# Last layer norm in groups of 4, 8, 8, 8 and 4 tiles, with hand-made statistics and eleven of sixteen residual adds on GpSimd

## The chip, the core and the metric

The kernel runs on one core of one Trainium2 chip. The core has five engines with an instruction queue each, which wait for one another by semaphores: PE (TensorE, matrix products), DVE (VectorE), ACT (ScalarE), POOL (GpSimd) and SP (SyncE, which here issues transfers). The metric is the device time of one execution in microseconds (us). A trace of one execution shows every instruction; its *span* runs from the first instruction to the last.

## What is computed

The input is 16 x 256 tokens of 128 features, all in 32-bit floats. Two blocks follow each other, each between two layer norms and with a residual add:

```python
x = x + _layernorm(attention(_layernorm(x)))
x = x + _layernorm(mixture_of_experts(_layernorm(x)))

def _layernorm(x, axis=-1, eps=1e-05):
    m = jnp.mean(x, axis=axis, keepdims=True)
    v = jnp.var(x, axis=axis, keepdims=True)
    return (x - m) / jnp.sqrt(v + eps)
```

Attention is causal, with batch normalised projections and low-rank weight updates. The mixture has 16 experts, each of which picks its 512 highest scoring tokens, and a shared expert for all tokens; the results of the experts are added up per token. The change concerns only the last line of the second block: the layer norm of the mixture's result and the add of `x`.

## The kernel before

The 4096 tokens are 32 tiles (`NT`) of 128 tokens (one for each partition) by 128 features. `x_sb` holds them all on the chip from the first block to the end, tile after tile. The mixture's result is gathered in a table in the chip's main memory (`ffn_sum` in the trace): the shared expert's part is stored there, and the experts' outputs are added to it by indirect transfers that POOL issues (L584). When the last of them has landed, the last stage begins. In it the 32 tiles are worked through in 8 groups (`NG`) of 4 tiles:

- **SP** loads the sums, one transfer of 256 KB for each group (L421), into the memory of `xT`, which is named `acc_sb` here. Four are under way at a time: load g waits until load g-4 has landed. Then it stores `x_sb` to the output, one transfer a group (L425), each when both add semaphores (`fin_ready_pool`, `fin_ready_dve`) have counted that group.
- **DVE** runs `last_norm` for group after group: four `bn_stats` (L1493), which make for each tile six numbers, the count, mean and count times variance of its even and its odd elements; a wait for its own results; four `bn_aggr` (L1498), which make mean and variance of them; `last_shift` of the group before (L1509), which makes -mean times the reciprocal root; the variance plus epsilon (`veps`, L1502), on which POOL waits; and `last_add` of the group two before (L1515), a residual add of 2 tiles at once. `last_shift` waits for POOL's power.
- **POOL** runs `last`: for each group the power -1/2 of 4 columns, a `tensor_tensor` with `neg_half` (L607), and then the residual add of the other 2 tiles of the group before (L613), when ACT has normalised them.
- **ACT** normalises each tile in place, 4 instructions a group (L1096), with scale `rstd` and bias `shiftm`, when the shift of the group is there.

The buffers `stat`, `mv`, `veps`, `rstd` and `shiftm` are double: group g uses half g % 2. What decides the order is the order of each engine's instructions as written, with counts on semaphores between engines. DVE works on group g+1's statistics ahead of group g's shift:

```python
                for i in range(4):
                    nc.vector.bn_aggr(mv[:, k, i, :], stat[:, k, i, :]).then_inc(fin_step, 1)
                if not isinstance(g, int) or g >= 1:
                    last_shift(g - 1, 1 - k)
                dve.wait_ge(fin_step, 8 * (g + 1))
                nc.vector.tensor_scalar(veps[:, k, :], mv[:, k, :, 1], EPS, None, ALU.add).then_inc(fin_var, 1)
                if not isinstance(g, int) or g >= 2:
                    last_add(g - 2)
```

The first groups are written out, the others stand in loops (`Fori`, `pipeline`) on DVE, POOL and ACT. Two other places of the kernel look alike and serve as places to read from: the first layer norm (`stats`, with the shift at L1137 and the power at L463), in which POOL does no adds, and the attention stage, in which POOL subtracts and multiplies (L511, L516) while DVE adds with two operands on the chip (L1224). The power of the batch norm (L469) has 3 columns, and small DVE instructions on 3 columns stand around it (L1171, L1173).

Of the kernel before, what the change touches and what calls it, by code (L numbers as in the profile page):

```python
# [9 lines left out]
ALU = mybir.AluOpType  # L10
# [37 lines left out]
def build(nc, x, low_rank_in, attn_w_in, ffn_w_in, w_experts, out):  # L48
# [29 lines left out]
    with ExitStack() as ctx:  # L78
# [19 lines left out]
        neg_half = sb("neg_half", [P, 4])  # L98
# [63 lines left out]
        rstd2 = sb("rstd2", [P, 2, 4])  # L162
        xr = sb("xr", [P, 2, 2, D])
# [175 lines left out]

        def normed(g, i, width):  # L340
            return xn[:, ds(g, 1), i, 0:width].rearrange("p a d -> p (a d)")
# [5 lines left out]
        def _(sp):  # L347
# [74 lines left out]
            for g in range(NG):  # L422
                sp.wait_ge(fin_ready_pool, g + 1)
                sp.wait_ge(fin_ready_dve, g + 1)
                sp.dma_start(out_v[:, 4 * g:4 * g + 4, :], x_sb[:, 4 * g:4 * g + 4, :]).then_inc(stored, 16)  # L425
# [4 lines left out]
        def _(pool):  # L430
# [26 lines left out]
            def first(h, k):  # L457
                if s := stage(h, k, 0, NG):
                    g = s[0]
                    pool.wait_ge(ln1_var, g + 1)  # L460

                    need(pool, ln1_done_act, 2 * (g - 1))
                    nc.gpsimd.tensor_tensor(rstd[:, k, :], veps[:, k, :], neg_half[:, :],  # L463
                                            ALU.pow).then_inc(ln1_rstd, 1)
# [40 lines left out]
            def body(h, k):  # L505
# [13 lines left out]
                if s := stage(h, k, 2, B + 2):  # L519
# [12 lines left out]
                    nc.gpsimd.tensor_tensor(rstd2[:, kk, :], veps2[:, kk, :], neg_half[:, :],  # L532
# [68 lines left out]
            def last(h, k):  # L601
                if s := stage(h, k, 0, NG):
                    g, _, kk = s
                    pool.wait_ge(fin_var, g + 1)

                    need(pool, fin_normed, 4 * (g - 1))
                    nc.gpsimd.tensor_tensor(rstd[:, kk, :], veps[:, kk, :], neg_half[:, :],  # L607
                                            ALU.pow).then_inc(fin_pow, 1)
                if s := stage(h, k, 1, NG):
                    g = s[0]  # L610
                    pool.wait_ge(fin_normed, 4 * g + 2)
                    t = ds(4 * g, 2)
                    nc.gpsimd.tensor_tensor(x_sb[:, t, :], x_sb[:, t, :], acc_sb[:, t, :],  # L613
                                            ALU.add).then_inc(fin_ready_pool, 1)

            pipeline(pool, last, NG + 1, 2, NG)
# [312 lines left out]
        def _(act):  # L929
# [161 lines left out]
            def last_norm(h, k):  # L1091
                g, _, kk = stage(h, k, 0, NG)
                act.wait_ge(fin_shift, g + 1)
                for i in range(4):
                    v = acc_sb[:, ds(4 * g + i, 1), :].rearrange("p a d -> p (a d)")
                    nc.scalar.activation(v, v, ACT.Identity, bias=shiftm[:, kk, i:i + 1],  # L1096
                                         scale=rstd[:, kk, i:i + 1]).then_inc(fin_normed, 1)

            pipeline(act, last_norm, NG, 2, NG)
# [3 lines left out]
        def _(dve):  # L1103
# [384 lines left out]
            def last_norm(h, j):  # L1488
                g = 4 * h + j
                k = j % 2  # L1490
                dve.wait_ge(sum_loaded[j], 16 * (h + 1))
                for i in range(4):
                    nc.vector.bn_stats(stat[:, k, i, :],  # L1493
                                       acc_sb[:, ds(4 * g + i, 1), :].rearrange("p a d -> p (a d)")).then_inc(fin_step, 1)
                dve.wait_ge(fin_step, 8 * g + 4)
                dve.sem_inc(dve_waited, 1)  # L1496
                for i in range(4):
                    nc.vector.bn_aggr(mv[:, k, i, :], stat[:, k, i, :]).then_inc(fin_step, 1)  # L1498
                if not isinstance(g, int) or g >= 1:
                    last_shift(g - 1, 1 - k)  # L1500
                dve.wait_ge(fin_step, 8 * (g + 1))
                nc.vector.tensor_scalar(veps[:, k, :], mv[:, k, :, 1], EPS, None, ALU.add).then_inc(fin_var, 1)  # L1502
                if not isinstance(g, int) or g >= 2:
                    last_add(g - 2)

            def last_shift(g, k):
                dve.wait_ge(fin_pow, g + 1)
                need(dve, fin_normed, 4 * (g - 1))
                nc.vector.scalar_tensor_tensor(out=shiftm[:, k, :], in0=mv[:, k, :, 0], scalar=-1.0, in1=rstd[:, k, :],  # L1509
                                               op0=ALU.mult, op1=ALU.mult).then_inc(fin_shift, 1)  # L1510

            def last_add(g):
                dve.wait_ge(fin_normed, 4 * g + 4)
                t = ds(4 * g + 2, 2)
                nc.vector.tensor_tensor(x_sb[:, t, :], x_sb[:, t, :], acc_sb[:, t, :], ALU.add).then_inc(fin_ready_dve, 1)  # L1515

            for g in range(4):
                last_norm(0, g)
            with dve.Fori(1, NG // 4) as h:
                for j in range(4):  # L1520
                    last_norm(h, j)
            last_shift(NG - 1, (NG - 1) % 2)
            last_add(NG - 2)
            last_add(NG - 1)

# [33 lines left out]
```

## Time and profile before

| | |
|---|---|
| time, median of 3 runs | 428.46 us (428.13 to 428.79) |
| span of the profiled execution (its own time is not listed beside it) | 425.7 us |
| first `bn_stats` of the last stage | 403.35 us |
| end of the last residual add | 422.51 us |
| busy in the span: PE, DVE, ACT, POOL | 308.6, 255.1, 165.0, 265.5 us |

Times of day in the trace are counted from the start of the span. The last stage is some 25 us at the end, in which PE has nothing to do. A row of the timeline gives start, duration, engine, line, operation, and what the instruction writes and reads; in square brackets stands how long its engine was idle before it and what ended that. Instructions of one engine overlap a little: the next one starts before the end of the one before.

### The profile page before, as it was taken

How to read it: one execution, taken by the hardware profiler on the slowest of the kernel's cores; microseconds unless marked ns; L12 is line 12 of the kernel's file. 1: busy time of each engine (PE TensorE's matmuls, PEld its weight loads, DVE VectorE, ACT ScalarE, POOL GpSimd, SP SyncE). 2: the span in 40 equal slices, each digit the busy share in tenths (PEclk: the TensorE clock that was granted, in tenths of full speed). 3: DMA queues.
4: the chain of work that ended last, by engine and by line, in shares of the span. 5: the costliest groups of instructions: out<-in, count | busy, mean ns of one | idle time of the engine just before them, and what ended most of it. 6: DMA issues, size and time to landing. Idle time of an engine off the chain costs nothing. (4 is left out here: it accounts for less than half of the span.)

```text
span 425.7 us, 6851 instructions
## 1 busy us (share of the span) xinstructions
PE 308.6 (73%) x1811; PEld 213.8 (50%) x1811; DVE 255.1 (60%) x828; ACT 165.0 (39%) x396; POOL 265.5 (62%) x282
## 2 busy tenths in 40 slices
PE   3979999873778888369997889696996788890000
PEld 1967888863445544236665556254572455460000
DVE  4844898887798888727775546264463455230094
ACT  2735877752433434124442333232332223210065
POOL 4436565567133332274887878877788888666475
PEclk9998999985699999759999989699798999696555
DMA  8500133222321010143555445555355434322474
GB/s 236 190 26 27 51 111 111 81 82 74 63 25 50 26 50 25 32 131 88 138 162 120 76 88 110 120 116 122 47 110 120 115 69 67 32 26 25 93 202 124
DMA packets 50348, 37.91 MB, mean 89 GB/s; under 512 B 12112, under 2 KB 44880, under 8 KB 50320
## 3 DMA queue, kind: packets, MB, share of 16 engines
q1 hardware_dynamic: 38688, 27.79, 21.7%
q0 software_dynamic: 11264, 8.92, 15.1%
q10 hardware_dynamic: 368, 0.86, 0.7%
q8 instruction: 12, 0.20, 0.2%
q14 instruction: 16, 0.13, 0.1%
HBM read 22.62 MB, written 10.75 MB: 78 GB/s over the span
## 5 line engine op out<-in xcount | busy, mean ns | idle before, releaser
L584 POOL DMA_INDIRECT ffn_sum<-eo,idx_out x64 | 101.1, 1580 | 26.5 <-issue 18.3
L562 POOL DMA_INDIRECT xg<-token_table,idx_in x64 | 68.8, 1074 | 30.9 <-issue 18.3
L1069 ACT ACTIVATE gelu<-bank 128x512 f32<-128x512 f32 x64 | 38.2, 597 | 91.9 <-PE bank L870 89.8
L1456 DVE TENSOR_TENSOR hid<-gelu,bank 128x512 f32<-128x512 f32 x64 | 44.0, 688 | 38.0 <-PE bank L870 37.2
L895 PEld LDWEIGHTS bank<-w_down,hid 128*128 128x128 f32 x512 | 58.9, 192 | 4.6 <-issue 3.7
L895 PE MATMUL bank<-w_down,hid 128*128 128x128 f32 x512 | 60.0, 275 | 0.9 <-issue 0.9
L868 PE MATMUL bank<-xgT_hi,w_gu_hi 128*128 128x512 f16 x128 | 54.6, 426 | 1.5 <-DVE xgT_lo L1421 1.5
L869 PE MATMUL bank<-xgT_lo,w_gu_hi 128*128 128x512 f16 x128 | 54.8, 428 | 0.0
L870 PE MATMUL bank<-xgT_hi,w_gu_lo 128*128 128x512 f16 x128 | 53.9, 421 | 0.0
L546 POOL TENSOR_TENSOR shid<-sgelu,sup 128x512 f32<-128x512 f32 x16 | 20.7, 1294 | 43.7 <-ACT sup L1038 43.7
L1421 DVE TENSOR_TENSOR xgT_lo<-bank,xgT_hi 128x512 f16<-128x512 f32 x16 | 11.1, 692 | 40.8 <-ACT xgT_hi L1060 40.8
L862 PE MATMUL bank<-ident,xg 128*128 128x128 f32 x64 | 12.6, 330 | 29.0 <-DMA xg<-token_table,idx_in 28.9
L862 PEld LDWEIGHTS bank<-ident,xg 128*128 128x128 f32 x64 | 8.6, 164 | 35.2 <-DMA xg<-token_table,idx_in 34.2
L1060 ACT ACTIVATE xgT_hi<-bank 128x512 f16<-128x512 f32 x16 | 9.6, 597 | 40.9 <-PE bank L862 40.9
L1096 ACT ACTIVATE xT<-xT,shiftm,rstd (+1 forms) x32 | 13.2, 482 | 30.6 <-DVE shiftm L1509 30.6
L870 PEld LDWEIGHTS bank<-xgT_hi,w_gu_lo 128*128 128x128 f16 x128 | 13.8, 108 | 19.1 <-issue 6.9
L532 POOL TENSOR_TENSOR rstd<-veps,neg_half 128x4 f32<-128x4 f32 x18 | 18.2, 1010 | 8.3 <-PE bank L731 3.5
L868 PEld LDWEIGHTS bank<-xgT_hi,w_gu_hi 128*128 128x128 f16 x128 | 13.7, 107 | 14.8 <-issue 6.3
L1224 DVE SCALAR_TENSOR_TENSOR x_sb<-f,rstd,x_sb 128x128 f32<-128x128 f32 (+1 forms) x32 | 18.7, 623 | 4.0 <-POOL rstd L532 4.0
L869 PEld LDWEIGHTS bank<-xgT_lo,w_gu_hi 128*128 128x128 f16 x128 | 13.5, 106 | 13.0 <-issue 4.3
L1412 DVE SCALAR_TENSOR_TENSOR w_gu_lo<-w_gu,w_gu_hi 128x1024 f16<-128x1024 f32 x16 | 19.5, 1220 | 0.1
L794 PE MATMUL bank<-ffn_w,shid 128*128 128x128 f32 x128 | 19.6, 302 | 0.0
(229 smaller groups left out, 651.6 us busy)
## 6 DMA issues: line engine op xcount, KB each, us to landing
w_gu<-in_w_experts SPq DMA_DIRECT2D x16, 512.0 KB, 4.2
w_down<-in_w_experts SPq DMA_DIRECT2D x16, 256.0 KB, 2.7
x_sb<-in_x SPq DMA_DIRECT2D x8, 256.0 KB, 5.1
xT_now<-xT SPq DMA_DIRECT2D x16, 128.0 KB, 2.0
token_table<-xr SPq DMA_DIRECT2D x16, 128.0 KB, 1.9
xT<-xrT SPq DMA_DIRECT2D x16, 128.0 KB, 2.0
ffn_sum<-sout SPq DMA_DIRECT2D x8, 256.0 KB, 2.3
xT<-ffn_sum SPq DMA_DIRECT2D x8, 256.0 KB, 3.7
```

Source lines behind the costliest of these rows:

```text
L546: nc.gpsimd.tensor_tensor(shid[:, k, c, :], sgelu[:, c, :], sup[:, c, :], ALU.mult).then_inc(sh_hid, 1)
L562: nc.gpsimd.indirect_dma_start(out=xg[:, k, t, :], out_offset=None, in_=table[:, :], in_offset=bass.IndirectOffsetOnAxis(ap=idx_in[:, k4, ...
L584: nc.gpsimd.indirect_dma_start(out=acc[:, :], out_offset=bass.IndirectOffsetOnAxis(ap=idx_out[:, k4, t:t + 1], axis=0), in_=eo[:, k, t, :] ...
L794: last = nc.tensor.matmul(bank[5][:, j * D:(j + 1) * D], shid[:, kk, c, j * P:(j + 1) * P], sd[:, c, :], start=c == 0, stop=c == SC - 1)
L862: last = nc.tensor.transpose(bank[1][:, t * P:(t + 1) * P], xg[:, k % 2, t, 0:D], ident[:, :])
L868: nc.tensor.matmul(dst, w_gu_hi[:, k, cols], xgT_hi[:, k, :], start=True, stop=False)
L869: nc.tensor.matmul(dst, w_gu_hi[:, k, cols], xgT_lo[:, k, :], start=False, stop=False)
L870: return nc.tensor.matmul(dst, w_gu_lo[:, k, cols], xgT_hi[:, k, :], start=False, stop=True)
L895: last = nc.tensor.matmul(made, hid[:, k, c, t * P:(t + 1) * P], w_down[:, k, c * P:(c + 1) * P], start=c == 0, stop=c == IC - 1)
L1069: nc.scalar.activation(gelu[:, c % 2, :], bank[2 + c % 2][:, :], ACT.Gelu, scale=1.0 / W_UP).then_inc(gelu_done, 1)
L1412: nc.vector.scalar_tensor_tensor(out=w_gu_lo[:, k, :], in0=w_gu[:, k, :], scalar=W_UP, in1=w_gu_hi[:, k, :], op0=ALU.mult, op1=ALU.subtrac ...
L1456: nc.vector.tensor_tensor(hid[:, kk % 2, c, :], gelu[:, c % 2, :], bank[4 + c % 2][:, :], ALU.mult).then_inc(hid_done, 1)
```

## The change

Groups are now the tile ranges of `LAST`: 4, 8, 8, 8 and 4 tiles. The pairs of tiles are numbered 0 to 15; the residual adds of the pairs in `ON_DVE` are DVE's, the other eleven POOL's, one instruction a pair as before. Each tile has its own place for statistics, so that no buffer is shared between groups. In place of `bn_aggr` and the epsilon, five DVE instructions put the halves together for a whole group: sums of the two means and of the two variances, the gap between the means, `within` (variances over D plus epsilon), the gap squared over four, and their sum `fin_veps`. POOL takes the power over the group's 4 or 8 columns and then does the adds of the group before. DVE makes three of a group's statistics, then the shift of the group before, then the other statistics, the adds of the group two before, and the five instructions. The loops of the last stage are written out on all three engines, and `neg_half` is 8 columns wide. SP counts pairs in place of groups.

```diff
+        LAST = ((0, 4), (4, 12), (12, 20), (20, 28), (28, 32))
+        ON_DVE = (1, 5, 9, 13, 15)
...
             for g in range(NG):
-                sp.wait_ge(fin_ready_pool, g + 1)
-                sp.wait_ge(fin_ready_dve, g + 1)
+                on_dve = sum(p < 2 * g + 2 for p in ON_DVE)
+                sp.wait_ge(fin_ready_pool, 2 * g + 2 - on_dve)
+                need(sp, fin_ready_dve, on_dve)
                 sp.dma_start(out_v[:, 4 * g:4 * g + 4, :], x_sb[:, 4 * g:4 * g + 4, :]).then_inc(stored, 16)
...
+            def last_pow(n):
+                lo, hi = LAST[n]
+                pool.wait_ge(fin_var, n + 1)
+                nc.gpsimd.tensor_tensor(fin_rstd[:, lo:hi], fin_veps[:, lo:hi], neg_half[:, 0:hi - lo],
+                                        ALU.pow).then_inc(fin_pow, 1)
+
+            def last_adds(n):
+                lo, hi = LAST[n]
+                for p in range(lo // 2, hi // 2):
+                    if p not in ON_DVE:
+                        pool.wait_ge(fin_normed, 2 * p + 2)
+                        t = slice(2 * p, 2 * p + 2)
+                        nc.gpsimd.tensor_tensor(x_sb[:, t, :], x_sb[:, t, :], acc_sb[:, t, :],
+                                                ALU.add).then_inc(fin_ready_pool, 1)
+
+            last_pow(0)
+            for n in range(1, len(LAST)):
+                last_pow(n)
+                last_adds(n - 1)
+            last_adds(len(LAST) - 1)
...
+            for n, (lo, hi) in enumerate(LAST):
+                act.wait_ge(fin_shift, n + 1)
+                for i in range(lo, hi):
+                    nc.scalar.activation(acc_sb[:, i, :], acc_sb[:, i, :], ACT.Identity, bias=fin_less[:, i:i + 1],
+                                         scale=fin_rstd[:, i:i + 1]).then_inc(fin_normed, 1)
...
+            SMALL = 4
+
+            def last_stats(lo, hi):
+                for i in range(lo, hi):
+                    if i % 4 == 0:
+                        dve.wait_ge(sum_loaded[i // 4 % 4], 16 * (i // 16 + 1))
+                    nc.vector.bn_stats(fin_stat[:, i, :], acc_sb[:, i, :]).then_inc(fin_step, 1)
+
+            def last_var(n):
+                lo, hi = LAST[n]
+                made = hi + SMALL * n
+                dve.wait_ge(fin_step, made)
+                nc.vector.tensor_tensor(fin_sums[:, lo:hi, :], fin_stat[:, lo:hi, 1:3], fin_stat[:, lo:hi, 4:6],
+                                        ALU.add).then_inc(fin_step, 1)
+                nc.vector.tensor_tensor(fin_gap[:, lo:hi], fin_stat[:, lo:hi, 1], fin_stat[:, lo:hi, 4],
+                                        ALU.subtract).then_inc(fin_step, 1)
+                dve.wait_ge(fin_step, made + 1)
+                nc.vector.tensor_scalar(fin_within[:, lo:hi], fin_sums[:, lo:hi, 1], 1.0 / D, EPS, ALU.mult,
+                                        ALU.add).then_inc(fin_step, 1)
+                dve.wait_ge(fin_step, made + 2)
+                nc.vector.scalar_tensor_tensor(out=fin_gap2[:, lo:hi], in0=fin_gap[:, lo:hi], scalar=0.25,
+                                               in1=fin_gap[:, lo:hi], op0=ALU.mult, op1=ALU.mult).then_inc(fin_step, 1)
+                dve.wait_ge(fin_step, made + 4)
+                nc.vector.tensor_tensor(fin_veps[:, lo:hi], fin_within[:, lo:hi], fin_gap2[:, lo:hi],
+                                        ALU.add).then_inc(fin_var, 1)
+
+            def last_shift(n):
+                lo, hi = LAST[n]
+                dve.wait_ge(fin_pow, n + 1)
+                nc.vector.scalar_tensor_tensor(out=fin_less[:, lo:hi], in0=fin_sums[:, lo:hi, 0], scalar=-0.5,
+                                               in1=fin_rstd[:, lo:hi], op0=ALU.mult, op1=ALU.mult).then_inc(fin_shift, 1)
+
+            def last_add(n):
+                lo, hi = LAST[n]
+                for p in ON_DVE:
+                    if lo <= 2 * p < hi:
+                        dve.wait_ge(fin_normed, 2 * p + 2)
+                        t = slice(2 * p, 2 * p + 2)
+                        nc.vector.tensor_tensor(x_sb[:, t, :], x_sb[:, t, :], acc_sb[:, t, :],
+                                                ALU.add).then_inc(fin_ready_dve, 1)
+
+            last_stats(*LAST[0])
+            last_var(0)
+            for n in range(1, len(LAST)):
+                lo, hi = LAST[n]
+                last_stats(lo, lo + 3)
+                last_shift(n - 1)
+                last_stats(lo + 3, hi)
+                if n >= 2:
+                    last_add(n - 2)
+                last_var(n)
+            last_shift(len(LAST) - 1)
+            for n in range(len(LAST) - 2, len(LAST)):
+                last_add(n)
```

## Rows read from the trace of the kernel before

**Rows 1.** The page: the chain that ended last, share of the span by line.

```profile
POOL ffn_sum L584 8%; DMA ffn_sum<-eo,idx_out 3%; POOL xg L562 3%; DVE stat L1493 2%; DVE mv L1498 1%; DMA xT<-ffn_sum 1%; DVE shiftm L1509 1%; DVE x_sb L1515 0%; POOL rstd L607 0%; DVE veps L1502 0%; ACTq L78 0%; ACT xT L1096 0%; POOLq L580 0%; DVEq L1496 0%; ACTq L1096 0%
```

**Rows 2.** The chain in order of time, last stage: start and us.

```profile
400.46 2.87 DMA xT<-ffn_sum
...
414.35 0.33 DVE x_sb L1515
414.68 0.79 DVE stat L1493 x4
```

**Rows 3.** Busy time of each engine by stretch, and the sum from 400 us.

```profile
403.00:406.00 3.00, 0.00 (x0) 0.00 (x0) 2.31 (x15) 0.00 (x0) 0.95 (x1) 0.50 1.02 294
...
sum 25.70, PE 0.00 PEld 0.00 DVE 15.54 ACT 13.17 POOL 13.85; mean PE 0.00 PEld 0.00 DVE 1.94 ACT 1.65 POOL 1.73
```

**Rows 4.** Timeline, DVE: two epsilons of the last stage, a group apart.

```profile
416.19 0.16 DVE L1502 TENSOR_SCALAR veps<-mv 128x4 f32<-128x4 f32 x1
...
418.19 0.16 DVE L1502 TENSOR_SCALAR veps<-mv 128x4 f32<-128x4 f32 x1
```

**Rows 5.** Timeline: the last group of the last stage.

```profile
418.51 1.04 POOL L607 TENSOR_TENSOR rstd<-veps,neg_half 128x4 f32<-128x4 f32 x1 [0.26 <-DVE veps L1502]
419.52 0.72 POOL L613 TENSOR_TENSOR x_sb<-x_sb,xT  x1
419.58 0.68 DVE L1509 SCALAR_TENSOR_TENSOR shiftm<-mv,rstd 128x4 f32<-128x4 f32 x1 [0.91 <-POOL rstd L607]
...
420.40 1.65 ACT L1096 ACTIVATE xT<-xT,shiftm,rstd  x4 [0.35 <-DVE shiftm L1509]
...
422.08 0.43 DVE L1515 TENSOR_TENSOR x_sb<-x_sb,xT 128x256 f32<-128x256 f32 x1 [1.48 <-ACT xT L1096]
```

**Rows 6.** Single lines: count, duration in ns min/median/max, first and last start, shapes.

```profile
L1137 DVE SCALAR_TENSOR_TENSOR shiftm<-mv,rstd x8: 127/130/165, 8.0 to 23.3; 128x4 f32<-128x4 f32 x8
L1509 DVE SCALAR_TENSOR_TENSOR shiftm<-mv,rstd x8: 131/369/682, 406.2 to 419.6; 128x4 f32<-128x4 f32 x8
L1224 DVE SCALAR_TENSOR_TENSOR x_sb<-f,rstd,x_sb x32: 338/685/769, 44.8 to 101.4; 128x128 f32<-128x128 f32 x20, 128x128 f32 x12
L469 POOL TENSOR_TENSOR bn<-bn,neg_half x1: 848/848/848, 29.0 to 29.0; 128x3 f32<-128x3 f32 x1
L607 POOL TENSOR_TENSOR rstd<-veps,neg_half x8: 1007/1032/1044, 405.0 to 418.5; 128x4 f32<-128x4 f32 x8
L1096 ACT ACTIVATE xT<-xT,shiftm,rstd x32: 477/478/493, 406.3 to 421.6; - x24, 128x128 f32<-128x128 f32 x8
```

**Rows 7.** Timeline, POOL and DVE in the attention stage.

```profile
82.51 0.61 POOL L511 TENSOR_TENSOR xr<-x_sb,mv 128x256 f32<-128x256 f32 x1
82.70 1.27 DVE L1224 SCALAR_TENSOR_TENSOR x_sb<-f,rstd,x_sb 128x128 f32 x2 [0.33 <-POOL rstd L532]
83.20 0.61 POOL L516 TENSOR_TENSOR xr<-xr,rstd 128x256 f32<-128x256 f32 x1
```

**Rows 8.** Timeline, DVE: small instructions, the second waiting for the first.

```profile
28.60 0.16 DVE L1171 TENSOR_TENSOR bn<-bank,bn 128x3 f32<-128x3 f32 x1 [0.56 <-PE bank L679]
28.80 0.17 DVE L1173 TENSOR_SCALAR bn<-bn 128x3 f32<-128x3 f32 x1
```

**Rows 9.** Timeline: the first group of the last stage.

```profile
403.35 0.87 DVE L1493 BATCH_NORM_STATS2 stat<-xT 128x6 f32<-128x128 f32 x4 [19.94 <-DMA xT<-ffn_sum]
...
404.79 0.17 DVE L1502 TENSOR_SCALAR veps<-mv 128x4 f32<-128x4 f32 x1
...
405.05 1.04 POOL L607 TENSOR_TENSOR rstd<-veps,neg_half 128x4 f32<-128x4 f32 x1 [6.42 <-DVE veps L1502]
406.18 0.13 DVE L1509 SCALAR_TENSOR_TENSOR shiftm<-mv,rstd 128x4 f32<-128x4 f32 x1
```

**Rows 10.** Timeline, SP: the last issue of a load of the sum.

```profile
406.70 0.38 SPq L421 DMA_DIRECT2D xT<-ffn_sum x1
```

**Rows 11.** The output stores of line 425: time from issue to landing.

```profile
DMA to landing us min/median/max: 2.3/2.3/2.5
```

More of the change, by code:

```diff
@@ L97, in build @@
         same_expert = sb("same_expert", [P, P])
-        neg_half = sb("neg_half", [P, 4])
+        neg_half = sb("neg_half", [P, 8])
         slot_row = sb("slot_row", [P, CAP], F16)
@@ L162, in build @@
         rstd2 = sb("rstd2", [P, 2, 4])
+        fin_stat = sb("fin_stat", [P, NT, 6])
+        fin_sums = sb("fin_sums", [P, NT, 2])
+        fin_gap = sb("fin_gap", [P, NT])
+        fin_gap2 = sb("fin_gap2", [P, NT])
+        fin_within = sb("fin_within", [P, NT])
+        fin_veps = sb("fin_veps", [P, NT])
+        fin_rstd = sb("fin_rstd", [P, NT])
+        fin_less = sb("fin_less", [P, NT])
         xr = sb("xr", [P, 2, 2, D])
@@ L462, in first @@
                     need(pool, ln1_done_act, 2 * (g - 1))
-                    nc.gpsimd.tensor_tensor(rstd[:, k, :], veps[:, k, :], neg_half[:, :],
+                    nc.gpsimd.tensor_tensor(rstd[:, k, :], veps[:, k, :], neg_half[:, 0:4],
                                             ALU.pow).then_inc(ln1_rstd, 1)
@@ L531, in body @@
                     need(pool, xr_ready, n - 2)
-                    nc.gpsimd.tensor_tensor(rstd2[:, kk, :], veps2[:, kk, :], neg_half[:, :],
+                    nc.gpsimd.tensor_tensor(rstd2[:, kk, :], veps2[:, kk, :], neg_half[:, 0:4],
                                             ALU.pow).then_inc(norm_pow, 1)
@@ L598, in _ @@
             pipeline(pool, experts, E + 1, E_LO, E_HI, E_TURN)
[L601 to L616, printed above, removed]
+            def last_pow(n):
[16 more added lines that the diff above has]
+            last_adds(len(LAST) - 1)
         @block.tensor
@@ L1088, in _ @@
             pipeline(act, experts, E, E_LO, E_HI, E_TURN)
[L1091 to L1099, printed above, removed]
+            for n, (lo, hi) in enumerate(LAST):
[3 more added lines that the diff above has]
+                                         scale=fin_rstd[:, i:i + 1]).then_inc(fin_normed, 1)
         @block.vector
@@ L1484, in _ @@
             pipeline(dve, experts, E + 1, E_LO, E_HI, E_TURN)
[L1488 to L1524, printed above, removed]
+            SMALL = 4
[4 more added lines that the diff above has]
+                    nc.vector.bn_stats(fin_stat[:, i, :], acc_sb[:, i, :]).then_inc(fin_step, 1)
```

## Prediction

> **What bounds the kernel now.** The page first: a span of 425.7 us, and in its chain of work that ended last the lines of the last layer norm (L1493 to L1515, L607, L1096) stand behind the indirect adds to ffn_sum [rows 1]. The chain in order of time then says where this stage begins: the first load of the sum, issued when the last scatter has landed, lands at 403.33 [rows 2], and 0.02 later the first bn_stats starts. Everything up to there is untouched, so only the 22.3 us behind it can move.
>
> The stretches show no engine full in these 25.7 us: DVE is busy 15.54, POOL 13.85, ACT 13.17 [rows 3]. So the question is what follows what. In the chain it is DVE, group after group: four bn_stats (0.79), four bn_aggr, the shift of the group before, the epsilon, one add (0.33) [rows 2]. The epsilons stand at 416.19 and 418.19, and so from group to group: 2.00 us for 4 tiles [rows 4]. DVE sits idle for want of GpSimd's power only once, 0.91 us in the last group [rows 5], because the shift of group g stands behind the statistics of group g+1: bn_stats and bn_aggr cover the power.
>
> Two more things are to be seen. First, the shift. In the first layer norm, where GpSimd does no adds, it takes 0.130 at the median; here it takes 0.369, up to 0.682 [rows 6]. In the last group the power ends at 419.55, GpSimd's next add runs 419.52 to 420.24, and the shift that starts at 419.58 ends at 420.26, with the add [rows 5]. A DVE instruction with two tensors in SBUF waits for a GpSimd add that runs, and the add that is queued right behind the power always starts first. The attention stage says it again: with GpSimd's subtraction and multiplication running from 82.51 and 83.20, two DVE instructions take 1.27 us [rows 7], where one alone takes 0.338 at best [rows 6]; the first gets in between the two, the second only when GpSimd has ended.
> Second, the power over 4 columns takes 1.007 to 1.044, over 3 columns 0.848 [rows 6]: 0.16 for a column.
>
> **The change, part by part.** I count from S(n), the end of group n's shift, to S(n+1); ACT starts 0.05 behind each. S(4) and the adds behind it then set the end.
>
> Statistics in halves. 32 bn_aggr and 8 epsilons go; five small DVE instructions for a group come. The nearest rows, 128x3 with one waiting on the other, start 0.20 apart and last 0.16 and 0.17 [rows 8]. Sums, and 0.08 behind them gap; within at 0.20, the square at 0.28, the last at 0.47: 0.63 to its end, and 0.05 from the last bn_stats: 0.68 (bounds 0.5 and 1.0, the latter with each step waiting for the one before: five by 0.20). Before, from 404.22 to 404.96, it was 0.74 for 4 tiles [rows 9]. For 8 tiles DVE thus saves about 0.8; that is the gain that the change can have, where DVE's own work is the bound.
>
> First group. 403.35 + 0.87 + 0.68 = 404.90; handing over to GpSimd takes 0.09 (404.96 to 405.05), the power 1.03, the shift 0.15: S(0) = 406.17, where 406.31 was [rows 9]. The loads behind it don't bind: the eighth, issued at 406.70 [rows 10], had to wait for the fourth to land, and the seventh, at least 0.38 earlier, for the third; their tiles are wanted from 407.8 and 406.4.
>
> Group of 8, from shift to shift. Only three bn_stats (0.6) stand ahead of the shift now, so the power is no longer covered, and the other five begin only behind it: 1.00 (0.07 before the shift's end, four slots of 0.1975 [rows 2], and 0.28 for the last). Then 0.68 and 0.09. The power over 8 columns is not in the trace. Below by the 4-column row, 1.03, above by twice that, 2.06; by the slope of 3 to 4 columns 1.03 + 4 x 0.16 = 1.67, which I take. Then GpSimd goes straight to an add of the group before, whose tiles ACT finished long ago, and the shift ends with it: 0.70 behind the power (419.55 to 420.26 [rows 5]; free it would be 0.15). Turn 1: 1.00 + 0.68 + 0.09 + 1.67 + 0.70 = 4.14, S(1) = 410.31. ACT, done with four tiles at 407.9, waits 2.5 us for it.
>
> Residual adds. In turn 2 DVE adds pair 1 between statistics and sums: 0.20 more, 4.34, S(2) = 414.65. In turn 3 GpSimd has three adds on its hands (pairs 2, 3 and 4, 0.72 each [rows 5]), the last two of which run to S(2) + 1.46; DVE's add of pair 5 wants to start at 0.92, waits, and ends at 1.75 where 1.33 would do: 0.42 more, 4.76, S(3) = 419.41. Bounds: nothing, if DVE gets in; the full 0.72.
> Turn 4 has one bn_stats left. DVE's add of pair 9 waits for pair 7 (to 0.71) and ends at 1.00; GpSimd's pair 8 then holds the sums back until 1.74; 0.47 more for the rest, 0.09, a power over 4 columns (queued behind those adds on GpSimd) 1.03, and 0.70: 4.03, S(4) = 423.44. Unhindered this turn would be 2.91.
>
> GPSIMD Engine Reference, 4.1 Engine selection, of the Trainium skill, speaks against the adds' move: two-input arithmetic on GpSimd is about twice as slow as on VectorE. The rows give 0.72 against 0.43, 1.7 times [rows 5]. By the page's ratio an add would take 0.86, and as all eleven stand somewhere on this path the sum would grow by an estimated 1.5 us.
>
> Tail. Behind S(4) DVE slips in pair 13 (0.29), GpSimd adds pairs 11, 12 and 14 until S(4) + 2.44, and DVE's pair 15, ready at 1.73, ends at 2.73: 426.17. Before, the last add ended at 422.51 [rows 5]. The stores follow as before (2.3 us to landing [rows 11]); the last three come 0.7 to 1.0 apart instead of 2.0. A store of 256 KB at the 294 GB/s of the loads' busiest stretch [rows 3] takes 0.9, so I add nothing; up to 0.4 is possible.
>
> The longer straight-line code of three engines and the wider constant I cost at nothing: the 20 us that DVE waits for the sum [rows 9] hide the fetching. Without that cover an engine would stall once for about a transfer's round trip, at most the 2.87 of the first load [rows 2].
>
> Sum: 426.17 - 422.51 = 3.66 us later. The span is 425.7, the median of the runs 428.46 (the execution of the profile has no separate time listed), so 2.8 lies around the span and stays: 428.46 + 3.66 = **432.1 us**, 0.85% slower.
>
> **The rivals.**
> 1. The wide power costs no more than a narrow one (GpSimd treats 8 columns as one piece of work). For it: an instruction has a fixed part, 0.37 by my slope. Against: the 3-column row. Three turns of 0.64 less: 430.2. If it stays at 1.67 but DVE's adds are not held up (0.42, 1.12 and 0.3 less): 430.3. Both are still slower.
> 2. Both at once: turns 3.50, 3.70, 3.70 and 2.91, S(4) = 419.98, the last adds 2.15 behind it at 422.13: 428.1, not to be told from no change. A measurement here tells no less than about 0.2%, 0.86 us.
> 3. DVE's instruction count is what matters, and the change is faster. Mechanism: the shift gets in ahead of GpSimd's add, and the power is flat; the turn falls to 2.95 and then 3.15, less than ACT's own 3.21 for eight tiles (four in 1.65, one alone 0.48, so 0.39 each [rows 5, 6]), ACT runs nearly gapless from 409.17 and the last add ends at 420.9: 426.9. The point from which this decides is the sum of the four turns: below 13.6 us (I have 17.27) the change gains. Against it: every shift with an add queued behind its power, seven of eight, ended with that add.
> VectorE: DVE Perf Modes, Rules for kernel authors, of the Trainium skill, stands on this rival's side: chained DVE instructions are to be made fewer. That 40 become 25 here agrees with the page; what the rows add is that DVE will wait for GpSimd, and there its count counts for nothing.
>
> **How the numbers follow.** Forecast, wide power and held-up adds: 0.60. One of the two alone (430.2, 430.3): 0.22. Rival 2: 0.10. Rival 3: 0.08. So slower by over 0.2%: 0.82, within 0.2%: 0.10, faster: 0.08. The range goes down to 428.9, into rival 2, and up to 434.0: the power at 2.06 adds 3 x 0.39 = 1.2, the chain of small instructions at 1.0 and the stores a little more. For the forecast alone it is 431.0 to 434.0.
>
> **What would show it.** Right: powers over 8 columns near 1.67; ACT in five bursts with gaps of about 2.5, 1.1, 1.5 and 0.8 us; DVE idle ahead of each shift, waiting for GpSimd's power; shifts of 0.6 to 0.7 but for the first; the last shift near 423.4. Wrong: powers near 1.0, shifts of 0.13 ahead of GpSimd's adds, ACT without gaps, or a stage that begins elsewhere than at 403.35.

## The result and the profile after

The change makes the kernel slower: 430.82 us against 427.46 (medians of 20 runs of each), a ratio of 1.0076 with a 95% interval of 1.0056 to 1.0097. The forecast was 3.66 us on 428.46, a ratio of 1.0085. The profiled execution took 429.84 us, with a span of 428.1.

From here on, *the stage* is the time from the first bn_stats to the end of the last residual add. Before, it is 422.51 - 403.35 = 19.16 us [rows 5, 9]. After, it begins at 402.49 and ends at 423.94 + 0.85 = 424.79: 22.30 us, 3.14 more. (The span grew by only 2.4, since this execution reached the stage 0.86 earlier. In the ten profiles of this study it begins between 402.09 and 404.15, for a part of the program that is the same in all.) The ratios below leave out slow executions, more than 1.5% above the fastest of their kernel, among them four of ten of before_no_pool_adds and two of twelve of regroup.

The page of the changed kernel, chain that ended last, by line: GpSimd's power (L616) now stands in it with 2% of the span, where before it had 0% [rows 1].

```profile
POOL ffn_sum L596 8%; DMA ffn_sum<-eo,idx_out 3%; POOL xg L574 3%; POOL fin_rstd L616 2%; DVE fin_stat L1506 1%; DVE fin_less L1529 1%; DMA xT<-ffn_sum 1%; DVE x_sb L1538 1%; ACT xT L1110 0%; DVE fin_sums L1512 0%; DVE fin_veps L1523 0%; DVE fin_within L1517 0%; DVE fin_gap L1520 0%; DVE fin_gap L1514 0%; ACTq L78 0%
```

The timeline of the changed kernel: the first group, the shift that ends turn 1, turns 3 and 4, and the end. A turn n runs from the end of group n-1's shift to the end of group n's, as in the prediction. L616 is the power, L625 GpSimd's adds, L1529 the shift, L1538 DVE's adds, L1512 to L1523 the five small instructions, L1110 ACT.

```profile
402.49 0.87 DVE L1506 BATCH_NORM_STATS2 fin_stat<-xT 128x6 f32<-128x128 f32 x4 [21.02 <-DMA xT<-ffn_sum]
...
405.20 0.16 DVE L1529 SCALAR_TENSOR_TENSOR fin_less<-fin_sums,fin_rstd 128x4 f32<-128x4 f32 x1 [0.57 <-POOL fin_rstd L616]
...
408.79 0.68 DVE L1529 SCALAR_TENSOR_TENSOR fin_less<-fin_sums,fin_rstd 128x8 f32<-128x8 f32 x1 [1.16 <-POOL fin_rstd L616]
...
411.41 1.65 POOL L616 TENSOR_TENSOR fin_rstd<-fin_veps,neg_half 128x8 f32<-128x8 f32 x1 [1.97 <-DVE fin_veps L1523]
413.02 2.09 POOL L625 TENSOR_TENSOR x_sb<-x_sb,xT 128x256 f32<-128x256 f32 x3
413.09 0.68 DVE L1529 SCALAR_TENSOR_TENSOR fin_less<-fin_sums,fin_rstd 128x8 f32<-128x8 f32 x1 [1.17 <-POOL fin_rstd L616]
413.69 1.05 DVE L1506 BATCH_NORM_STATS2 fin_stat<-xT 128x6 f32<-128x128 f32 x5
413.81 3.19 ACT L1110 ACTIVATE xT<-xT,fin_less,fin_rstd 128x128 f32<-128x128 f32 x8 [1.12 <-DVE fin_less L1529]
414.67 0.72 DVE L1538 TENSOR_TENSOR x_sb<-x_sb,xT 128x256 f32<-128x256 f32 x1
...
416.04 1.65 POOL L616 TENSOR_TENSOR fin_rstd<-fin_veps,neg_half 128x8 f32<-128x8 f32 x1 [0.93 <-DVE fin_veps L1523]
417.66 2.27 POOL L625 TENSOR_TENSOR x_sb<-x_sb,xT 128x256 f32<-128x256 f32 x3
417.73 0.68 DVE L1529 SCALAR_TENSOR_TENSOR fin_less<-fin_sums,fin_rstd 128x8 f32<-128x8 f32 x1 [1.17 <-POOL fin_rstd L616]
...
418.44 3.19 ACT L1110 ACTIVATE xT<-xT,fin_less,fin_rstd 128x128 f32<-128x128 f32 x8 [1.45 <-DVE fin_less L1529]
418.53 0.81 DVE L1538 TENSOR_TENSOR x_sb<-x_sb,xT 128x256 f32<-128x256 f32 x1
419.27 0.68 DVE L1512 TENSOR_TENSOR fin_sums<-fin_stat 128x8 f32<-128x8 f32 x1
...
420.50 1.02 POOL L616 TENSOR_TENSOR fin_rstd<-fin_veps,neg_half 128x4 f32<-128x4 f32 x1 [0.57 <-DVE fin_veps L1523]
421.49 3.02 POOL L625 TENSOR_TENSOR x_sb<-x_sb,xT 128x256 f32<-128x256 f32 x4
421.55 0.68 DVE L1529 SCALAR_TENSOR_TENSOR fin_less<-fin_sums,fin_rstd 128x4 f32<-128x4 f32 x1 [1.13 <-POOL fin_rstd L616]
...
423.94 0.85 DVE L1538 TENSOR_TENSOR x_sb<-x_sb,xT 128x256 f32<-128x256 f32 x1 [1.38 <-ACT xT L1110]
```

Read the third turn from shift to shift. The shift that starts at 413.09, the end of turn 2, ends at 413.77, with the first of three GpSimd adds that began at 413.02. Five bn_stats follow and run at their usual pace beside the other adds (1.05 for five). DVE's own add starts at 414.67 and takes 0.72 in place of 0.41, since GpSimd's third add runs to 415.11. Then come the five small instructions, and GpSimd can only now take the power, 1.65 for eight columns, for which DVE waits 1.17 us. ACT, whose eight tiles take 3.19, waits 1.45. In the fourth turn DVE's add (0.81) and the sums (0.68 in place of 0.17) are both held up.

The single lines of the changed kernel (count, ns min/median/max) answer to [rows 6]: of five shifts only the first, with no add behind its power, is short, and the power's median is that of eight columns.

```profile
L1529 DVE SCALAR_TENSOR_TENSOR fin_less<-fin_sums,fin_rstd x5: 164/679/680, 405.2 to 421.5; 128x8 f32<-128x8 f32 x3, 128x4 f32<-128x4 f32 x2
L616 POOL TENSOR_TENSOR fin_rstd<-fin_veps,neg_half x5: 1019/1637/1648, 404.1 to 420.5; 128x8 f32<-128x8 f32 x3, 128x4 f32<-128x4 f32 x2
```

Who waited for whom in that stage: DVE's wait for the power has become 5.2 us in five groups, where it was 0.91 in one [rows 5].

```profile
DVE fin_less L1529 <- POOL fin_rstd L616: 5.2, 5, 1.2
```

### The profile page after: what moved, and what is told of

Its sections match the earlier page's. It is cut to its first block and busy times, and to the rows that moved or that the text cites. A ratio compares the mean times of both kernels' runs of the same rounds, so it can differ in the third digit from the quotient of the medians.

```text
span 428.1 us, 6745 instructions
## 1 busy us (share of the span) xinstructions
PE 307.6 (72%) x1811; PEld 212.3 (50%) x1811; DVE 254.9 (60%) x807; ACT 164.6 (38%) x396; POOL 266.4 (62%) x282
## 5 line engine op out<-in xcount | busy, mean ns | idle before, releaser
L878 PE MATMUL bank<-ident,xg 128*128 128x128 f32 x64 | 11.4, 305 | 28.3 <-DMA xg<-token_table,idx_in 28.3
L1110 ACT ACTIVATE xT<-xT,fin_less,fin_rstd 128x128 f32<-128x128 f32 x32 | 12.8, 481 | 34.7 <-DVE fin_less L1529 34.7
L884 PEld LDWEIGHTS bank<-xgT_hi,w_gu_hi 128*128 128x128 f16 x128 | 13.6, 106 | 14.6 <-issue 6.1
L1506 DVE BATCH_NORM_STATS2 fin_stat<-xT 128x6 f32<-128x128 f32 x32 | 7.0, 277 | 21.0 <-DMA xT<-ffn_sum 21.0
```

What stands on the lines that cost most here:

```text
L878: last = nc.tensor.transpose(bank[1][:, t * P:(t + 1) * P], xg[:, k % 2, t, 0:D], ident[:, :])
L884: nc.tensor.matmul(dst, w_gu_hi[:, k, cols], xgT_hi[:, k, :], start=True, stop=False)
```

## The experiments

All eight are told here, in two sets of four. The table gives the stage by the one profile of each, from the start of the first bn_stats to the end of the last add (us from the start of the span), and the ratio of times to the kernel before with its 95% interval. The stage is the finer measure: 0.2% of the time is 0.86 us, and the first group, in which the changed kernel and four of its variants do the same work, takes 2.86 or 2.87 us in all five (changed, narrow_power, no_pool_adds, shift_first, regroup).

| kernel | starts | ends | stage, us | ratio to before |
|---|---|---|---|---|
| before | 403.35 | 422.51 | 19.16 | 1 |
| changed | 402.49 | 424.79 | 22.30 | 1.0076 (1.0056 to 1.0097) |
| narrow_power | 402.50 | 422.92 | 20.42 | 1.0030 (0.9998 to 1.0062) |
| no_pool_adds | 403.09 | 422.35 | 19.26 | 0.9978 (0.9959 to 0.9997) |
| shift_first | 404.15 | 426.27 | 22.12 | 1.0083 (1.0045 to 1.0120) |
| stats_first | 403.41 | 423.94 | 20.53 | 1.0043 (1.0019 to 1.0068) |
| halves_alone | 402.50 | 425.29 | 22.79 | 1.0117 (1.0070 to 1.0165) |
| adds_alone | 403.52 | 423.78 | 20.26 | 1.0039 (1.0006 to 1.0072) |
| before_no_pool_adds | 402.09 | 419.68 | 17.59 | 0.9909 (0.9865 to 0.9953) |
| regroup | 402.10 | 419.46 | 17.36 | 0.9956 (0.9927 to 0.9985) |

### narrow_power: is the power's width on the path?

```diff
+            step(nc.gpsimd.memset(fin_rstd[:], 1.0))
...
                 pool.wait_ge(fin_var, n + 1)
+                hi = lo + 4
                 nc.gpsimd.tensor_tensor(fin_rstd[:, lo:hi], fin_veps[:, lo:hi], neg_half[:, 0:hi - lo],
```

> The changed kernel, but GpSimd takes the power over the first 4 columns of every group only; the reciprocal roots of the other tiles are a constant, so half of the groups of 8 are normalised with a wrong scale. The stage from the first bn_stats to the end of the last residual add is 22.30 us in the changed kernel and 19.16 before. Theory (the power's width stands on the path): three powers fall from 1.64 to 1.03, the stage to 20.5, the time by 1.8 us, still slower than before by 0.3%. Rival A (the wide power is covered by other work): the stage stays at 22.3. Rival B (the width is the whole loss): 19.2.

The stage is 20.42, 1.88 less. That is three times 0.63, as much as the three powers became shorter; nothing took their place. The width is 60% of the loss of 3.14. Timeline of this kernel, third power:

```profile
414.80 1.02 POOL L618 TENSOR_TENSOR fin_rstd<-fin_veps,neg_half 128x4 f32<-128x4 f32 x1 [0.93 <-DVE fin_veps L1525]
```

### no_pool_adds: do GpSimd's adds hold DVE up?

```diff
             for n in range(1, len(LAST)):
                 last_pow(n)
-                last_adds(n - 1)
-            last_adds(len(LAST) - 1)
...
-                sp.wait_ge(fin_ready_pool, 2 * g + 2 - on_dve)
```

> The changed kernel without GpSimd's eleven residual adds: 22 of 32 tiles leave without the second residual block's layer norm added. Theory (a running GpSimd add holds up DVE's two-input instructions): all five shifts take 0.16 and end 0.19 behind the power, where four of them now end 0.72 behind it; the adds of pairs 5 and 9 and the sums of the last group are no longer held up (0.3 and 0.9); the stage falls to 19.3, with ACT's last group queued behind its group before. Rival (DVE waits for the power alone, the adds only lengthen the tail): shifts stay at 0.68 and the stage at some 21.7.

The stage is 19.26, 3.04 less. Timeline of this kernel: the shift behind the third wide power, DVE's add and the sums in the fourth turn.

```profile
416.96 0.17 DVE L1526 SCALAR_TENSOR_TENSOR fin_less<-fin_sums,fin_rstd 128x8 f32<-128x8 f32 x1 [1.16 <-POOL fin_rstd L615]
...
417.24 0.41 DVE L1535 TENSOR_TENSOR x_sb<-x_sb,xT 128x256 f32<-128x256 f32 x1
417.57 0.16 DVE L1509 TENSOR_TENSOR fin_sums<-fin_stat 128x8 f32<-128x8 f32 x1
```

They took 0.68, 0.81 and 0.68 in the changed kernel and take 0.17, 0.41 and 0.16 here, and ACT's last twelve tiles run in one piece. So GpSimd's adds cost the changed kernel about as much as the whole loss. But the kernel before pays for its own: without them its stage is 17.59 (before_no_pool_adds, below), 1.57 less. Like for like, the change makes the stage 19.26 - 17.59 = 1.67 longer where GpSimd does no adds and 3.14 longer where it does, so 1.47 of the loss of 3.14 goes with the adds and 1.67 is there without them. The latter is near the 1.88 of the power's width; as far as the two causes add up, 1.47 + 1.88 = 3.35 accounts for the loss and leaves 0.21 too much. DVE still waits 1.16 for each wide power here. (The time is 0.2% below before's although the stage is 0.10 longer: 0.44 less lies between the last add and the end of the span. What is left of the difference is within the interval.)

### shift_first: would letting the shift go first do?

```diff
                 last_pow(n)
+                pool.wait_ge(fin_shift, n + 1)
                 last_adds(n - 1)
```

> The changed kernel, but GpSimd waits for the shift of group n before it does the adds of group n-1; nothing is left out. Theory (the hold-up is a matter of who comes first, and the adds must stand somewhere): four shifts fall from 0.68 to 0.16, 2.1 us together, but all three adds of a group now stand behind the shift, in front of DVE's own add and of the five small instructions, and the third and fourth turn give some 0.9 and 1.0 back; the stage is 21.4 to 22.4. Rival (the held-up shift is all that the adds cost): 20.2.

The stage is 22.12, within the theory's range; its last add is GpSimd's, at 423.21 + 3.06 = 426.27. All shifts are short now, and what they gained went to what stands behind them: turns 1 and 2 are 0.5 shorter each, but turns 3 and 4 are 0.16 and 0.10 longer, and the tail is 0.58 longer, because GpSimd's last four adds now start behind the last shift. Timeline of this kernel, the fourth turn:

```profile
419.04 0.17 DVE L1530 SCALAR_TENSOR_TENSOR fin_less<-fin_sums,fin_rstd 128x8 f32<-128x8 f32 x1 [1.17 <-POOL fin_rstd L616]
...
419.28 2.28 POOL L625 TENSOR_TENSOR x_sb<-x_sb,xT 128x256 f32<-128x256 f32 x3 [0.28 <-DVE fin_less L1530]
419.32 0.96 DVE L1539 TENSOR_TENSOR x_sb<-x_sb,xT 128x256 f32<-128x256 f32 x1
420.21 0.68 DVE L1513 TENSOR_TENSOR fin_sums<-fin_stat 128x8 f32<-128x8 f32 x1
...
420.93 0.66 DVE L1518 TENSOR_SCALAR fin_within<-fin_sums 128x4 f32<-128x4 f32 x1
```

DVE's add takes 0.96, the sums 0.68, and `within` (420.93) 0.66 in place of 0.17: each has to wait until one of the three adds from 419.28 to 421.56 has ended. The adds have to stand somewhere, and between the shift and the next power DVE has nothing but such instructions and bn_stats.

### stats_first: is the power uncovered because of DVE's order?

```diff
-                last_stats(lo, lo + 3)
+                last_stats(lo, hi)
                 last_shift(n - 1)
-                last_stats(lo + 3, hi)
```

> The changed kernel, but DVE makes all statistics of group n ahead of the shift of group n-1, in place of three tiles' only; nothing is left out. Theory (the power of 1.64 is uncovered because only 0.6 us of statistics stand ahead of the shift): with 1.58 us there the first shift comes 0.4 later, each of the next turns is up to 1.0 shorter, part of which GpSimd's adds take back, since the five small instructions now stand right behind the shift, where these adds run; the stage falls to 20.5. Rival (order on DVE does not matter, it works as much as before): 22.3.

The stage is 20.53. The first shift ends at 406.90, 3.49 into the stage in place of 2.87, and DVE's wait falls to 0.20 for the first two wide powers; for the third, with only the last four tiles' statistics ahead of the shift, it is 0.98. GpSimd's adds take part of it back, since the five small instructions now lie beside them. Timeline of this kernel, third turn:

```profile
412.56 2.37 POOL L625 TENSOR_TENSOR x_sb<-x_sb,xT 128x256 f32<-128x256 f32 x3
412.63 0.68 DVE L1529 SCALAR_TENSOR_TENSOR fin_less<-fin_sums,fin_rstd 128x8 f32<-128x8 f32 x1 [0.20 <-POOL fin_rstd L616]
...
413.57 0.69 DVE L1512 TENSOR_TENSOR fin_sums<-fin_stat 128x16 f32<-128x16 f32 x1
...
414.30 0.67 DVE L1517 TENSOR_SCALAR fin_within<-fin_sums 128x8 f32<-128x8 f32 x1
```

### halves_alone: one part of the change, the statistics

```diff
-                for i in range(4):
-                    nc.vector.bn_aggr(mv[:, k, i, :], stat[:, k, i, :]).then_inc(fin_step, 1)
+                nc.vector.tensor_tensor(half_sums[:, k, :, :], stat[:, k, :, 1:3], stat[:, k, :, 4:6],
+                                        ALU.add).then_inc(fin_step, 1)
+                nc.vector.tensor_tensor(half_gap[:, k, :], stat[:, k, :, 1], stat[:, k, :, 4],
+                                        ALU.subtract).then_inc(fin_step, 1)
+                dve.wait_ge(fin_step, 8 * g + 5)
+                dve.sem_inc(dve_waited, 1)
...
+                nc.vector.tensor_tensor(veps[:, k, :], half_within[:, k, :], half_gap2[:, k, :],
+                                        ALU.add).then_inc(fin_var, 1)
```

> The kernel before with one part of the change: bn_aggr replaced by the four instructions on the halves and the epsilon by their sum, in groups of 4, in the order and with the adds of before. Stage from the first bn_stats to the last residual add: 19.16 us before. Theory (what counts is the ring epsilon, power, GpSimd add, held-up DVE instruction, next epsilon): bn_aggr ran beside GpSimd's add, the small instructions are held up by it, so that gap, square, shift and last sum stand behind it; a turn grows from 2.00 to 2.2 or 2.3 and the stage to 20.5 to 21.3. Rival (DVE's instruction count counts): 40 instructions of before become 40 here for groups of 4, so the stage stays at 19.2, or is 0.5 shorter for the cheaper ones.

The stage is 22.79: the direction of the theory, but 1.5 above its range. The turn is 2.59, not 2.2 or 2.3. Timeline of this kernel, the small instructions of the first group (first and last) and one later turn:

```profile
403.52 0.17 DVE L1501 TENSOR_TENSOR half_sums<-stat 128x8 f32<-128x8 f32 x1 [0.15 <-DVE stat L1497]
...
404.18 0.16 DVE L1516 TENSOR_TENSOR veps<-half_within,half_gap 128x4 f32<-128x4 f32 x1
...
413.51 1.04 POOL L611 TENSOR_TENSOR rstd<-veps,neg_half 128x4 f32<-128x4 f32 x1 [0.86 <-DVE veps L1516]
...
414.53 0.72 POOL L617 TENSOR_TENSOR x_sb<-x_sb,xT  x1
414.60 0.67 DVE L1501 TENSOR_TENSOR half_sums<-stat 128x8 f32<-128x8 f32 x1
...
415.77 0.16 DVE L1516 TENSOR_TENSOR veps<-half_within,half_gap 128x4 f32<-128x4 f32 x1
...
416.09 1.05 POOL L611 TENSOR_TENSOR rstd<-veps,neg_half 128x4 f32<-128x4 f32 x1 [0.85 <-DVE veps L1516]
```

The sums, which I had thought would get in ahead of GpSimd's add, start 0.07 behind it and are held to its end. The whole chain of small instructions then stands behind the add, where bn_aggr stood beside it: power, add, small instructions, next power. Not all of the excess is the exchange, though. In each group of this kernel two more of DVE's waits for its own results than before carry a semaphore instruction, some 0.1 each, which the changed kernel has not. In the first group, where no add runs, the chain takes 0.82 (403.52 to 404.34) against 0.63 in the changed kernel (403.40 to 404.03), so an estimated 0.19 of a turn, or over seven turns 1.3 of the 3.63 by which the stage grew, is theirs, and some 2.3 is left for the exchange of instructions. Without them the turn would be near 2.4 and the stage near 21.5, which no run shows. So the runs show that this part costs, put alone into the order of before, but not that it costs more than the whole change.

### adds_alone: one part of the change, the adds

```diff
+                    if k == 0 and not (isinstance(g, int) and g == NG - 1):
+                        pool.wait_ge(fin_normed, 4 * g + 4)
+                        t = ds(4 * g + 2, 2)
+                        nc.gpsimd.tensor_tensor(x_sb[:, t, :], x_sb[:, t, :], acc_sb[:, t, :],
+                                                ALU.add).then_inc(fin_ready_pool, 1)
...
-                if not isinstance(g, int) or g >= 2:
+                if (not isinstance(g, int) or g >= 2) and j % 2 == 0:
                     last_add(g - 2)
```

> The kernel before with one part of the change: eleven of sixteen residual adds on GpSimd, pairs 1, 5, 9, 13 and 15 on DVE, in groups of 4 with bn_aggr. Theory (a GpSimd add holds up DVE): in every second group GpSimd's second add holds the epsilon up for 0.7 more, and DVE saves 0.33 on an add; three times 0.4 more, stage 20.0 to 20.6 in place of 19.16. Rival (DVE is relieved of three adds): 18.2.

The stage is 20.26, in the theory's range, but not by the way that I gave: the second add did not hold up the epsilon, which slipped in ahead of it at 414.70. It held up GpSimd itself, whose next power starts as it ends. Timeline of this kernel: GpSimd's two adds, the epsilon between them, and the power.

```profile
414.04 0.72 POOL L616 TENSOR_TENSOR x_sb<-x_sb,xT  x1
...
414.70 0.15 DVE L1510 TENSOR_SCALAR veps<-mv 128x4 f32<-128x4 f32 x1
414.75 0.73 POOL L621 TENSOR_TENSOR x_sb<-x_sb,xT  x1
...
415.43 1.02 POOL L610 TENSOR_TENSOR rstd<-veps,neg_half 128x4 f32<-128x4 f32 x1
```

### before_no_pool_adds: what set the turn of 2.00 before?

```diff
                     pool.wait_ge(fin_normed, 4 * g + 2)
-                    t = ds(4 * g, 2)
-                    nc.gpsimd.tensor_tensor(x_sb[:, t, :], x_sb[:, t, :], acc_sb[:, t, :],
-                                            ALU.add).then_inc(fin_ready_pool, 1)
...
-                sp.wait_ge(fin_ready_pool, g + 1)
```

> The kernel before without GpSimd's eight residual adds: 16 of 32 tiles leave without the second residual block's layer norm added. Theory (GpSimd's add closes the ring that sets the turn of 2.00 before): shifts take 0.13, a turn is DVE's own work, 0.79 + 0.15 + 0.31 + 0.12 + 0.08 + 0.33 = 1.78, and the stage 17.6. Rival (DVE's work alone set the turn of 2.00): 19.2.

The stage is 17.59; the theory said 17.6. The turn of before was not DVE's work alone. It was a ring of epsilon, power (1.03), GpSimd's add (0.72) and the shift held up by it, and then the next epsilon: 2.00. Power, add and shift of one turn of the kernel before, between the two epsilons of [rows 4]:

```profile
416.52 1.03 POOL L607 TENSOR_TENSOR rstd<-veps,neg_half 128x4 f32<-128x4 f32 x1 [0.27 <-DVE veps L1502]
...
417.52 0.72 POOL L613 TENSOR_TENSOR x_sb<-x_sb,xT  x1
...
417.89 0.37 DVE L1509 SCALAR_TENSOR_TENSOR shiftm<-mv,rstd 128x4 f32<-128x4 f32 x1
```

Without the add a turn takes 1.84, as the epsilons of this kernel's timeline show. The theory had put DVE's own work at 1.78, so that the stage fits to 0.01 is in part luck.

```profile
410.36 0.17 DVE L1498 TENSOR_SCALAR veps<-mv 128x4 f32<-128x4 f32 x1
...
412.20 0.17 DVE L1498 TENSOR_SCALAR veps<-mv 128x4 f32<-128x4 f32 x1
```

The time fell by more than the stage, 0.9% or 3.9 us (interval 2.0 to 5.8), and the rest of that is not explained; the lower end agrees with the stage and 0.5 less between the last add and the end of the span. The median of all ten executions is 425.21, 2.65 below before's 427.86.

### regroup: a version after the theory

```diff
+        LAST = ((0, 4), (4, 10), (10, 18), (18, 26), (26, 32))
...
+            def last_add(lo, hi):
+                dve.wait_ge(fin_normed, hi)
+                nc.vector.tensor_tensor(x_sb[:, lo:hi, :], x_sb[:, lo:hi, :], acc_sb[:, lo:hi, :],
+                                        ALU.add).then_inc(fin_ready_dve, 1)
...
+            last_stats(*LAST[2])
+            last_shift(1)
+            last_var(2)
+            last_stats(*LAST[3])
+            last_shift(2)
+            last_var(3)
+            last_add(0, 4)
+            last_stats(*LAST[4])
+            last_shift(3)
+            last_var(4)
+            last_add(4, 8)
+            last_add(8, 12)
+            last_shift(4)
```

> A version after the theory; nothing is left out. All residual adds are DVE's, four tiles at a time, and GpSimd only takes powers; groups of 4, 6, 8, 8 and 6 tiles; all statistics of group n stand ahead of the shift of group n-1 (except for the first), so that a power of 1.65 lies beside 1.58 us of statistics; DVE's adds are written behind each group's five instructions and later. Theory: no instruction is held up, ACT starts at 2.9 and runs without gaps from the second group on, its 32 tiles end at 17.0 and the last add at 17.5, where before has 19.16 and the changed kernel 22.30; 0.4% faster than before. Rival A (a power on GpSimd holds up DVE's adds as an add does): the add of the first four tiles waits 1 to 1.5 for the third power; 18.0 to 18.6. Rival B (DVE becomes the bound with sixteen adds more): above 19.2.

The stage is 17.36, 1.80 shorter than before and 4.94 shorter than the changed kernel's, and the time is 0.44% below before's (interval 0.15% to 0.73%): it beats both. What of this is due to the order, to the groups and to the move of all adds to DVE was not separated. Timeline of this kernel, ACT's second burst, one of DVE's adds of four tiles and the power beside it, and the last add:

```profile
407.89 11.11 ACT L1096 ACTIVATE xT<-xT,fin_less,fin_rstd 128x128 f32<-128x128 f32 x28 [1.25 <-DVE fin_less L1515]
...
410.89 0.68 DVE L1520 TENSOR_TENSOR x_sb<-x_sb,xT 128x512 f32<-128x512 f32 x1
411.05 2.02 POOL L613 TENSOR_TENSOR fin_rstd<-fin_veps,neg_half 128x8 f32<-128x8 f32 x1 [0.85 <-DVE fin_veps L1509]
...
413.75 1.29 DVE L1520 TENSOR_TENSOR x_sb<-x_sb,xT 128x512 f32<-128x512 f32 x2
413.91 1.70 POOL L613 TENSOR_TENSOR fin_rstd<-fin_veps,neg_half 128x6 f32<-128x6 f32 x1 [0.84 <-DVE fin_veps L1509]
...
419.04 0.42 DVE L1520 TENSOR_TENSOR x_sb<-x_sb,xT 128x256 f32<-128x256 f32 x1 [0.34 <-ACT xT L1096]
```

ACT does 28 tiles without a gap, in 11.11 us, and with them sets the end of the stage. Rival A fell, though not by the add at 410.89, which begins ahead of its power: of the two adds from 413.75 the second begins and ends within the power of 413.91 to 415.61, and was not held up. It went the other way: the power over eight columns that starts 0.16 into that add takes 2.02 in place of 1.64, and the one over six, beside the adds from 413.75, 1.70 in place of 1.32.

## Why the prediction was right

By its own steps, in us from the first bn_stats:

| step | predicted | measured |
|---|---|---|
| S(0) | 2.82 | 405.36 - 402.49 = 2.87 |
| turn 1 | 4.14 | 409.47 - 405.36 = 4.11 |
| turn 2 | 4.34 | 413.77 - 409.47 = 4.30 |
| turn 3 | 4.76 | 418.41 - 413.77 = 4.64 |
| turn 4 | 4.03 | 422.23 - 418.41 = 3.82 |
| tail | 2.73 | 424.79 - 422.23 = 2.56 |
| stage | 22.82 | 22.30 |

**The power over eight columns.** Taken as 1.67 by a slope from two rows, it measured 1.64 to 1.65, and over six columns 1.32 (regroup). narrow_power shows that all that it costs above the narrow one was on the path.

**Held-up instructions.** Every shift behind which GpSimd had an add queued took 0.68; no_pool_adds shows the cause and shift_first that the order alone is no cure. All three rivals fell, rival 1 in both halves: the wide power costs 0.6 more than the narrow one, and DVE's adds are held up. The four turns sum to 16.87, above the 13.6 from which rival 3 would have decided.

**The uncovered power.** stats_first shows it: with all statistics ahead of the shift, DVE waits 0.20 in place of 1.17 for two of the three wide powers.

**What was mis-sized.** The stage came out 0.52 shorter than the sum. Most is in the last two turns and the tail, in the term of GpSimd's adds in a row: the sum put 0.72 for each and let each wait for the whole of a DVE add between them (0.29). In fact three in a row take 2.09, 0.685 from start to start, and one DVE add between them makes that 2.27, only 0.18 more. The working around the span was off too: 2.8 was put for what lies around it, and the changed kernel's profiled execution has 429.84 - 428.1 = 1.7, so the profiled execution of before was one about 1 us faster than the 428.46 that the forecast counts from, and the median of 20 runs is 427.46. Since only the difference counts, the forecast was not touched by it.

**The pace of before.** Here my reading was incomplete. The prediction took the turn of 2.00 for DVE's work, as the chain of waits shows it, and the saving of 0.8 for 8 tiles for the gain that the change can have. But a DVE instruction that is held up counts as busy and so stands in the chain as DVE's; before_no_pool_adds shows that the ring through GpSimd set that turn. bn_aggr cost little in it, because it is one of the instructions that run beside a GpSimd add, and the small instructions put in its place are not (halves_alone, where this was more than the semaphore instructions' share). The sum did not need this step, since it counted from shift to shift.

## What to carry to other kernels

Before instructions are exchanged for fewer or cheaper ones, look in the trace at what ran beside them: two DVE instructions of one length can differ in whether a GpSimd instruction holds them up. Where three engines hand a small result round, write down the ring and its sum (here epsilon, power, add, shift: 2.00 us); only what shortens the ring, or covers its longest step with independent work queued ahead of the wait, shortens the stage. Making groups larger halves the number of hand-overs, but it lengthens the step that grows with width and needs as much more independent work ahead of the wait.

## What the runs showed of the hardware

**Who is held up.** While a GpSimd add of 128x256 ran, DVE's instructions with two inputs in SBUF waited, and so did a `tensor_scalar` with one input (`within`, 0.66 and 0.67 in place of 0.17). bn_stats did not (five in 1.05 beside two adds of the changed kernel), nor did bn_aggr (four in 0.38 beside an add in adds_alone). I had counted only two-input instructions. SBUF — State Buffer, "SBUF: two separate sides", of the Trainium skill, says that VectorE and GpSimd share one pair of ports, which whichever starts first holds for its whole length: an instruction of VectorE's in a two-port mode or with two SBUF inputs (the latter only against a GpSimd instruction that reads SBUF), or a GpSimd instruction. The held-up adds and sums agree; `within` does if it ran in a two-port mode, which no trace here shows.

**A power did not hold up a DVE add.** Where this section of the Trainium skill has a GpSimd instruction hold the pair for its whole length, regroup differs: of two DVE adds of four tiles that began at 413.75, the second ran within a power (413.91 to 415.61), and both together took 1.29, where one alone took 0.68. The other way a DVE add does delay a power that starts beside it: by 0.38 in both cases of regroup, where 0.52 of the add was left, by 0.14 in before_no_pool_adds (1.17 at 406.88, with 0.30 left), and not at all in the kernel before (1.03 at 410.52, with 0.16 left). All four fit a power that waits for the add's end from some 0.15 after its own start, an estimate from these rows. The measurement decides; why an add of GpSimd's holds DVE up and a power did not was not looked into, and only the one DVE add put the power to the test.

**The power's price.** 0.85, 1.03, 1.32 and 1.64 us for 3, 4, 6 and 8 columns ([rows 6], regroup, the changed kernel): close to a straight line of 0.16 a column above 0.37.
